# A two-layer model's state-space scan on one core: transposed windows cut by DMA, residual added on TensorE, the last chunk's work spread over batches 1 to 4

### What does this kernel compute?

```
X_main = silu(conv(Xn @ W_up1.T));  pp = X_main @ W_ll.T + b_ll
delta  = softplus(pp[..., :D]);  Bm, Cm = pp[..., D:D+N], pp[..., D+N:]      # D = 256, N = 16
A_bar  = exp(delta * A);  U = X_main * zoh * delta * Bm
H = A_bar_t * H + U_t;  y_t = sum_n C_t[n] * H[:, n]                          # per token t
Y_proj = (Y_ssm * silu(Xn @ W_up2.T)) @ W_down.T + b_down
x = x + (xn + Y_proj) + ffn(xn)
```

### Which lines change?

Three DMAs for each half of the rows bring the windows of a batch from `xm` into `xw` (two buffers), so ScalarE's copy goes and `turn` becomes one full transpose for each window and half. In batches 0 to 5 TensorE adds the residual into the projection's bank, and ScalarE copies the bank out. VectorE's four `last_steps` go from batch 0 to step 11 of batches 1 to 4, and ScalarE's exponentials and logarithms of that chunk from batch 0 to batch 1. The last tie counts, and batch 0's preparation, take other places in TensorE's order; two matmuls stand ahead of the first batch; the weights of two experts load in batch 5.

```diff
-                    if b == 0 and s < 12:
+                    if b == 0 and s < 4:
                         dve.wait_ge(S["dve_link"], link.n)
-                        if s < 4:
-                            add_log(2 + s)
-                        elif s >= 8:
-                            last_steps(s - 8)
-                        dve_at["steps" if s > 3 else "logs"] = link.n
+                        add_log(2 + s)
+                        dve_at["logs"] = link.n
+                    if 0 < b < 5 and s == 11:
+                        dve.wait_ge(S["dve_link"], link.n)
+                        last_steps(b - 1)
+                        dve_at["steps"] = link.n
...
-                    if s == 14 and b > 0:
+                    if s == 14 and b == NB - 1:
                         residual(b - 1, bank[6])
...
+            def windows(b):
+                if b > 0:
+                    sp.wait_ge(S["xw_in"], b * 96)
+                of = xm[:, :, b * L:(b + 1) * L]
+                to = xw[:, b % 2, :, :, :, :]
+                for q in range(WN):
+                    for j in range(2):
+                        first = int(q + j == 0)
+                        at = STARTS[q] + P * j - 1
+                        sp.dma_start(to[:, :, q, j, first:WK], of[:, :, at + first:at + WK]).then_inc(S["xw_in"], 16)
...
-                    for j in range(2):
-                        at = STARTS[q] + P * j
-                        m = pe.matmul(o[64 * j:64 * j + 64, :], xcur[:, h, at:at + 64], ident[:, :], start=True, stop=True,
-                                      skip_group_check=True)
+                    m = pe.transpose(o, xw[:, b % 2, h, q, :, :].rearrange("p j c -> p (j c)"), ident[:, :])
...
+                adds = b < NB - 2
...
+                    if adds:
+                        pe.matmul(o[:, c * P:(c + 1) * P], ident[:, :], acc[:, 2 * b + c, :], start=True, stop=False)
...
-                if g == 52:
+                if g == 50:
                     count_ties(0)
                     count_ties(1)
-                if g == 55:
+                if g == 52:
                     count_ties(2)
...
+            for _ in range(2):
+                pe.matmul(bank[5][:, :], ident[:, :], ident[:, None, :].broadcast_to([P, 4, P]), start=True, stop=True)
             for b in range(NB):
                 main(b, b % 2, b < NB - 1)
...
-                nc.scalar.activation(xcur[:, :, 1:1 + L], xm[:, :, bass.ds(b * L, L)], ACT.Copy).then_inc(S["xcur_ready"], 1)
...
+            def summed_out(b):
+                act.wait_ge(S["dn_ready"], b + 2)
+                nc.scalar.activation(acc[:, 2 * b:2 * b + 2, :].rearrange("p t d -> p (t d)"), bank[6][:, 0:L], ACT.Copy
+                                     ).then_inc(S["dn_evac"], 1)
...
+                    if b > 1 and s == 5:
+                        summed_out(b - 2)
...
-                    if not later(b, 1):
-                        if s == 0:
-                            size_parts(NC - 1)
-                        if s == 1:
+                    if b == 0 and s == 0:
+                        size_parts(NC - 1)
+                    if b == 1:
+                        if s == 3:
                             size_exps(NC - 1)
                         if s == 7:
                             logarithms((6, 7))
```

More of the change, by code:

```diff
@@ L111, in layer_pair @@
         bands = [xnTw[:, :], hb[:, 1936:1936 + 4 * GW]]
-        xcur = sb("xcur", [P, NH2, XW])
+        xw = sb("xw", [P, 2, NH2, WN, 2, 64])
         bcur = sb("bcur", [BG, XW])
@@ L125, in layer_pair @@
         brow = sb("brow", [P, P])
-        ekt = sb("ekt", [P, SLOTT * E1])
+        ekt = dga[:, 0:SLOTT * E1]
         blank = sb("blank", [P, ROW1])
@@ L226, in layer_pair @@
         ys = w1f[:, 4 * P:8 * P].rearrange("p (k d) -> p k d", k=4)
-        xsT = sb("xsT", [P, 2, P])
+        xsT = dga[:, SLOTT * E1:SLOTT * E1 + 2 * P].rearrange("p (a d) -> p a d", a=2)
         w1s = xm[:, 0, 0:2 * HID].rearrange("p (a h) -> p a h", a=2)
@@ L272, in layer_pair @@
                  "ps_ready ps_free psd_ready psd_free ab_ready scanned dw_ready c_out c_in00 c_in01 c_in10 c_in11 z_pool z_dve y_done "
-                 "bw_done bd_in0 bd_in1 xcur_ready rest_ready sp_ps sp_free pro_x pro_xe pro_bt pro_bte bd_ready ld_p brow_ps brow_sb bias_in dg_ready "
+                 "bw_done bd_in0 bd_in1 xw_in rest_ready sp_ps sp_free pro_x pro_xe pro_bt pro_bte bd_ready ld_p brow_ps brow_sb bias_in dg_ready "
                  "cb_ready m_ready t1_ready yg_ready dn_ready dn_evac "
@@ L928, in _ @@
             sp.dma_start(rows.rearrange("(p t) r -> p t r", p=P)[:, :, 0:P], xn[:, :, :]).then_inc(S["rows_x"], 16)
-            sp.wait_ge(S["pool_link"], 3)
+            def windows(b):
[8 more added lines that the diff above has]
+                        sp.dma_start(to[:, :, q, j, first:WK], of[:, :, at + first:at + WK]).then_inc(S["xw_in"], 16)
+            sp.wait_ge(S["pool_link"], 4)
+            sp.wait_ge(S["psd_free"], 4 + 2)
+            for b in range(2):
+                windows(b)
             for e in range(E0):
@@ L978, in c_spread @@
                                  ).then_inc(S[f"c_in{par}{k}"], 16)
+                if b + 2 < NB:
+                    windows(b + 2)
             c_spread(0)
@@ L982, in _ @@
             sp.dma_start(rows.rearrange("(p t) r -> p t r", p=P)[:, :, P:ROW], gts[:, :, :]).then_inc(S["rows_g"], 16)
[L984 to L988, removed]
+            for b in range(1, NB):
                 c_spread(b)
+                if b == 5:
+                    sp.wait_ge(S["dve_link"], dve_at["steps"])
+                    for e in range(2):
+                        weights(e)
             sp.wait_ge(S["z_pool"], by_pool(6, 15))
@@ L1127, in turn @@
                     o = M0[:, q * DI + h * P:q * DI + (h + 1) * P] if q < 2 else M1[:, h * P:(h + 1) * P]
-                    for j in range(2):
-                        at = STARTS[q] + P * j
-                        m = pe.matmul(o[64 * j:64 * j + 64, :], xcur[:, h, at:at + 64], ident[:, :], start=True, stop=True,
-                                      skip_group_check=True)
+                    m = pe.transpose(o, xw[:, b % 2, h, q, :, :].rearrange("p j c -> p (j c)"), ident[:, :])
                 return m
             def pro1a(b):
-                pe.wait_ge(S["xcur_ready"], b + 1)
+                pe.wait_ge(S["xw_in"], (b + 1) * 96)
                 if b > 0:
@@ L1153, in pro1b @@
                 for h in range(NH2):
-                    pe.matmul(M1[:, L:2 * L], wbc[:, h, :], xcur[:, h, 1:1 + L], start=(h == 0), stop=(h == NH2 - 1),
+                    pe.matmul(M1[:, L:2 * L], wbc[:, h, :], xm[:, h, b * L:(b + 1) * L], start=(h == 0), stop=(h == NH2 - 1),
                               skip_group_check=True)
@@ L1185, in down @@
                     pe.wait_ge(S["pro_xe"], min(b + 3, NB))
+                adds = b < NB - 2
+                if b == 0:
+                    pe.wait_ge(S["bias_in"], 1)
                 for c in range(2):
+                    if adds:
+                        pe.matmul(o[:, c * P:(c + 1) * P], ident[:, :], acc[:, 2 * b + c, :], start=True, stop=False)
                     for j in range(2):
-                        m = pe.matmul(o[:, c * P:(c + 1) * P], yg[:, j, c * P:(c + 1) * P], wdn[:, j, :], start=(j == 0), stop=(j == 1))
+                        m = pe.matmul(o[:, c * P:(c + 1) * P], yg[:, j, c * P:(c + 1) * P], wdn[:, j, :],
+                                      start=(j == 0 and not adds), stop=(j == 1))
                 m.then_inc(S["dn_ready"], 1)
@@ L1370, in widen @@
                     m.then_inc(S["psd_ready"], 1)
-                    if j == NC - 1 and q == 0:
+                    if j == NC - 1 and q == 1:
                         pe.wait_ge(S["rows_x"], 16)
@@ L1376, in widen @@
                         pro1b(0)
-                    if j == NC - 1 and q == 1:
-                        pro2(0)
             def steps(j):
@@ L1396, in steps @@
                     m.then_inc(S["sp_ps"], 1)
+                    if j == NC - 1 and h == 0:
+                        pro2(0)
             for j in range(NC):
@@ L1796, in main @@
                         if s == 10 and e == 0:
-                            act.wait_ge(S["dve_link"], dve_at["steps"])
+                            act.wait_ge(S["dve_link"], dve_at["placed"])
                             nc.scalar.activation(stairs[:, :, P], iota_p[:, 0:NT], ACT.Copy, scale=0.0, bias=-1.0)
@@ L1804, in main @@
                             stair(e, (s - 10) % 16 * 2 + t)
+                    if b > 1 and s == 5:
+                        summed_out(b - 2)
                     if more:
-                        if s == 2:
-                            rows_now(b + 1)
                         if s == 13:
@@ L1848, in _ @@
                         nc.scalar.activation(gate[:, h, j * CH:(j + 1) * CH], bank[q][:, :], ACT.Silu).then_inc(S["psd_free"], 1)
-                    if j == NC - 1 and q == 0:
```

(15 more changed lines are left out.)

### What does the profiler show before the change?

One profiled execution on the slowest core, in us unless ns is written; L12 is line 12 of the kernel. 1 busy time (PEld: TensorE's weight loads), 2 busy tenths in 40 slices (PEclk: granted clock), 3 DMA queues, 4 the chain that ended last, 5 costly groups with the idle time before them and its releaser, 6 DMA issues.

```text
span 561.4 us, 14195 instructions
## 1 busy us (share of the span) xinstructions
PE 501.7 (89%) x4743; PEld 359.5 (64%) x4744; DVE 405.5 (72%) x1007; ACT 326.6 (58%) x794; POOL 366.9 (65%) x333
## 2 busy tenths in 40 slices
PE   2999987869999999999899999896799899999980
PEld 0733445546667676666566776453567899999970
DVE  6456649898989999999982345588676766666664
ACT  2687679757898988987234335056755444444420
POOL 3278685778799999999786777602667145455550
PEclk9999996879999999999999999997999899999995
DMA  7899923070642615527526546797111222222107
GB/s 222 141 181 346 295 90 90 8 289 5 218 137 94 229 20 219 148 100 245 170 58 178 175 151 204 214 369 259 44 47 55 53 52 57 61 60 54 50 10 224
DMA packets 70639, 78.93 MB, mean 141 GB/s; under 512 B 18225, under 2 KB 56232, under 8 KB 67642
## 3 DMA queue, kind: packets, MB, share of 16 engines
q1 hardware_dynamic: 63850, 65.28, 37.4%
q0 software_dynamic: 5392, 11.76, 8.5%
q10 hardware_dynamic: 1344, 1.18, 0.7%
HBM read 56.65 MB, written 22.59 MB: 141 GB/s over the span
## 4 chain that ended last, share of the span: by engine, by line
PE 72%; DVE 14%; DMA 4%; issue 4%; ACT 3%; POOL 1%; SPq 1%; DVEq 0%; POOLq 0%; ACTq 0%
PE banks L1203 10%; PE banks L1213 10%; PE banks L1667 9%; PE banks L1654 8%; PE banks L1430 5%; PE banks L1290 5%; PE banks L1364 3%; DVE arena L571 3%; PE banks L1130 2%; PE banks L1394 2%; PE banks L1450 2%; PE banks L1507 2%; PE banks L1154 1%; DVE hbuf L769 1%; PE banks L1188 1%
## 5 line engine op out<-in xcount | busy, mean ns | idle before, releaser
L2117 POOL TENSOR_TENSOR arena<-arena,bd 128x512 f32<-128x512 f32 x121 | 153.5, 1296 | 26.2 <-DVE arena L571 20.4
L571 DVE TENSOR_TENSOR_SCAN arena<-banks,arena 128x256 f32<-128x256 f32 x256 | 154.9, 668 | 10.0 <-PE banks L1203 9.9
L1791 ACT ACTIVATE arena<-delta,nega 128x256 f32<-128x256 f32 x256 | 109.8, 497 | 29.1 <-PE banks L1213 20.2
L2213 POOL DMA_INDIRECT pair_rows<-w1b,xnT x48 | 50.1, 1044 | 58.3 <-DVE w1b L858 51.2
L1667 PE MATMUL banks<-arena,hbuf 128*128 x384 | 54.7, 285 | 0.7 <-issue 0.2
L1654 PE MATMUL banks<-xsT,xm 128*128 128x128 f32 x384 | 51.1, 276 | 0.8 <-DVE acc L832 0.8
L1667 PEld LDWEIGHTS banks<-arena,hbuf 128*128 128x128 f32 x384 | 46.5, 191 | 3.5 <-issue 2.0
L1654 PEld LDWEIGHTS banks<-xsT,xm 128*128 128x128 f32 x384 | 46.6, 192 | 1.4 <-DVE acc L832 1.0
L1203 PE MATMUL banks<-xnT,xnw 44*128 44x172 f32 x384 | 39.8, 343 | 6.0 <-DVE arena L571 3.4
L2161 POOL DMA_INDIRECT expert_rows<-gate,zbuf x32 | 35.2, 1099 | 14.8 <-issue 8.8
L1879 ACT ACTIVATE hbuf<-banks,colv 128x512 f32<-128x512 f32 x32 | 22.0, 688 | 37.5 <-PE banks L1290 36.8
(11 more groups left out here) (313 smaller groups left out, 989.7 us busy)
## 6 DMA issues: line engine op xcount, KB each, us to landing
bd<-c_rows SPq DMA_DIRECT2D x16, 1024.0 KB, 9.1
expert_rows<-blank SPq DMA_DIRECT2D x8, 1024.0 KB, 9.1
xnT<-expert_rows SPq DMA_DIRECT2D x4, 1024.0 KB, 5.1
bd<-in_w SPq DMA_DIRECT2D x4, 1024.0 KB, 13.9
arena<-in_w SPq DMA_DIRECT2D x4, 1024.0 KB, 14.2
slots_in<-blank POOLq DMA_DIRECT2D x1, 3120.0 KB
xnT<-slots_in SPq DMA_DIRECT2D x48, 65.0 KB
xnw<-expert_rows SPq DMA_DIRECT2D x3, 1024.0 KB
```

Source lines behind the costliest of these rows:

```text
L571: m = V.tensor_tensor_scan(ring[:, s, r, :], dw_view(s)[:, 2 * (s % 2) + r, :], ring[:, s, r, :], 0.0, ALU.add, ALU.mult)
L1791: m = nc.scalar.activation(ring[:, s, r, :], delta[:, half(s), bass.ds(b * L, L)], ACT.Exp, scale=negs[:, half(s), n:n + 1])
L2117: nc.gpsimd.tensor_tensor(ring[:, s, :, :], ring[:, s, :, :], c_view(par, s), ALU.mult).then_inc(S["z_pool"], 1)
L2213: nc.gpsimd.indirect_dma_start(out=yd, out_offset=bass.IndirectOffsetOnAxis(ap=xs[:, u, P:P + 1].bitcast(I32), axis=0), in_=ys[:, u % 4, : ...
```

### How long did it take before?

| | us |
|---|---|
| median of three | 564.65 |
| lowest, highest | 562.90, 569.03 |
| profiled execution, its time | 563.26 |
| profiled execution, its span | 561.4 |
| busy: PE, DVE, ACT, POOL | 501.7, 405.5, 326.6, 366.9 |
| chain that ended last: PE, DVE, DMA | 72%, 14%, 4% |

### What happened to the run time?

Slower: a run takes 0.89% more time than it did.

| | before | after |
|---|---|---|
| median, us | 564.94 (19 runs) | 569.48 (19 runs) |
| lowest to highest, us | 559.0 to 569.03 | 563.54 to 575.73 |
| profiled execution, span | 561.4 | 568.1 |
| chain that ended last: PE, DVE | 72%, 14% | 69%, 19% |

The ratio of after to before is 1.0089, 95% interval 1.006 to 1.0117: 0.9% slower where 1.3% faster was forecast. The ratio leaves out executions in a slower state, so it is not quite that of the two medians.

What follows compares the result with a forecast made beforehand. TensorE was taken to set the pace in middle batches (22.98 us), VectorE close behind at 21.38 us. The terms -8 - 2 + 3 - 1 = -8 us, shaded to -7, gave 557.5 us, range 551 to 566.

Steps and rivals of the forecast that it cites:

- the price of the moved operations in their new place: Batches 1 to 4: VectorE gets 2.34 us more, 23.3 us, above TensorE; 0.8 us a batch comes back, 3 us in all.
- The clock: Batch 0's first half runs at a granted clock of 0.67; read as part of why that batch is longer.
- The forecast's strongest way to the other side: VectorE's step 11 burst stalls fills in four batches, +9 us, with two other parts: about 571.5 us; slower 0.08.
- the added matmuls: In the slower case, the added residual matmuls cost TensorE 0.55 us in six batches, +3 us.
- a batch 0 that gives back only 5 us: In the slower case, batch 0 is held by ScalarE and gives back only 5 us.
- the band within 1%: Whole kernel: a time within 1% of before, chance 0.34; faster by over 1% had 0.58.
- Batch 0 was to be about 8 us shorter: Batch 0: VectorE's four pairs, 8.8 us, and the logarithms' table loads leave it, about 8 us saved.
- The logarithms' two table loads: Batch 0: the logarithms' table loads were to be gone from it, as part of its about 8 us.
- Another 2 us: Ahead of the batches: earlier tie counts and a warmer TensorE should give 2 us.
- TensorE's balance: Transposes save TensorE 0.7 us, the added residual in the projection loses 0.55 us: slightly better.
- the three last batches together: Batches 5 to 7, where VectorE does not bound, keep something of TensorE's gain, 1 us together.

### Why was the prediction wrong?

The main cause of the outcome is the place to which VectorE's last-chunk operations were moved, step 11 of batches 1 to 4. There GpSimd has two or three multiplications left to do; the first of VectorE's two operations ended only when these were done (0.3 to 0.6 us behind the last of them, in all four batches), and TensorE, which in these batches of the kernel before was busy for all but 0.1 us, stands idle and twice falls to half its clock. Batches 1 to 4 took 16.54 us more than before. With the operations left out there they took 89.8 instead of 107.75 us and the kernel 0.982 of the time of the kernel before; with them in place but GpSimd's three multiplications cut to 8 columns they took 89.9 us, and the kernel 0.984.

- The step that failed is the price of the moved operations in their new place: the forecast had 0.8 us a batch come back, 3 us in all, and it was 16.54 us. It took the durations that the operations had in batch 0 (1.81 to 2.34 us a pair) and laid them against the slack of VectorE's and TensorE's busy time in a middle batch. Two things were wrong in it. The durations of batch 0 already held a wait for GpSimd, one multiplication at a time; in the middle batches GpSimd is busy for 22.46 of 22.98 us and has two or three left when a pair begins, and the pairs took 4.02, 2.78, 4.18 and 3.08 us. Free of it they take 0.76, 1.29, 1.28 and 1.29. And a wait in one place is not spread over a batch's slack: it stops TensorE by 2.21, 0.98, 2.45 and 1.28 us.
- The clock was left out of what comes back. It was read in batch 0 of the kernel before (0.67, over the first 11 of that batch's 33 us; the whole had 0.78) and counted as a gain there, but not asked of the new waits. With dummy matmuls in the waits the clock stayed at 1.00 and the four batches fell by 8.1 us, so this is about half of the loss.
- The forecast's strongest way to the other side, that the pairs stall the fills in four batches by 9 us, was the right kind of event; it had a chance of 0.08 for slower by more than 1%, and no clock in it. Its other two parts, the added matmuls as a loss of 3 us and a batch 0 that gives back only 5 us, did not happen. The measured 0.9% lies in the band within 1%, which had 0.34, but not by a way that the forecast described.
- Batch 0 was to be about 8 us shorter and was 10.66, from 33.06 to 22.40. With VectorE's operations and ScalarE's part put back there it took 30.75 us, so moving them away is worth 8.35 us there and the size was right; the other 2.3 us come from the rest of the change. The logarithms' two table loads, of 1.28 us each, were not gone from that stretch as argued: they came at 111.85 and 114.31 us, still in it, but TensorE was busy throughout.
- Another 2 us were to come ahead of batch 0, from earlier tie counts and a warmer TensorE. It was 2.0 (1.5 to 3.4 in the other changed kernels), but the size came out by luck. The last tie count ends at 78.5 instead of 85.4 us, much more than 2 us earlier; but the two matmuls that were to warm TensorE stand in the chain with 3.71 us, almost all of it at half clock, and the fills behind them still ran at half clock. No run leaves these matmuls out.
- TensorE's balance held about: six full transposes and the added residual left batch 5 0.35 us shorter, where the three last batches together were to keep 1 us. In the other changed kernels batch 5 took between 0.36 us less and 0.26 us more than before.

To the end of batch 5 the account closes: -2.0 - 10.66 + 16.54 - 0.35 = 3.5 us. The profiled execution was 6.7 us longer, and the other 3.2 us lie in the stretch behind, where these seven kernels' profiled executions took between 318 and 325 us, the kernel before the least, in no order that goes with the change; they are not put down to it. Of the 3.2 us 1.7 are one group of 16 matmuls, some 150 us behind the batches measured here, that took 3.75 us at a granted clock of 0.50 where the kernel before took 2.02 at 1.00; the same group was slow in three of the other changed kernels and not in two, and what decides it is open. Putting the operations and ScalarE's part back into batch 0 gave 562.6 us and a ratio of 0.9984 (0.9928 to 1.0041): the loss is gone, but a gain of the rest, 5 us in that trace by the end of batch 5, is not shown by the times.

On the collision the Trainium skill, in "SBUF — State Buffer", section "Who interferes with whom", says that a VectorE operation with two inputs in SBUF contends with a GpSimd one that reads SBUF, that `tensor_scalar` can contend too in a two-port mode, and that whoever issues first holds the port pair for the whole instruction while the other fully blocks. The traces agree that it blocks, but differ on how long, and the measurement decides: with the pairs split, one `tensor_scalar` that took 0.68 us some 9 us later took 4.35 us, outlasted by three multiplications that all began after it, and in the changed kernel the first one was outlasted by three of which two began after it. It was not always so: six of the split operations began with one multiplication running and only one to come, and five of them were through in 0.68 to 0.95 us while GpSimd was held up instead. GpSimd's spans are rough in a profile, but the ends fit in both kernels: 130.06 and 130.35, 129.43 and 129.73 us.

On the clock the Trainium skill, in "TensorE: Matmul & The Clock Gate", section "What's actually happening", says that the throttled state is the default and activity releases it. The traces agree as to direction: the fills went from 1.15 to 2.09 us each after idle times of 2.21 and 2.45 us, and stayed at 1.15 where dummy matmuls filled part of the waits.

### What carries over to other kernels?

Work that moves from one stage to another does not keep its duration: look at which engine it meets in the new place, and for VectorE operations from SBUF to SBUF, such as these, read on GpSimd's timeline there how many of its operations are still to come, not its busy share. Where TensorE sets the pace, price a new wait of 2 us with the clock that may follow it, here about as much again, and ask first whether something can fill the wait. Splitting the pair did not make VectorE's part cheaper (15.1 us for 14.1 in sum); most of its operations were cheap (0.68 to 0.95 us) only where GpSimd had no more than one multiplication to come, and not in every such place.

### What did the runs show that was not expected?

- One VectorE operation of 128x512 took 4.35 us when GpSimd had three multiplications of about 1.25 us each to do, and 0.68 us some 9 us later, when it had one running and one to come.
- Idle times of TensorE of 2.21 and 2.45 us in otherwise full batches were followed by some 10 and 14 us at half clock, and with the pairs split 2.54 and 2.43 us by a shorter time (granted clock 0.93 and 0.88 over the batch, for 0.82 and 0.78); idle times of 0.98 and 1.28 us by none.
- Two matmuls of 512 columns in fp32, put there to keep TensorE warm, took 3.35 to 3.78 us in the six kernels that have them. In three of these the fills right behind them ran at full clock or nearly (1.15 to 1.26 us), in three at half (2.09 us), though the kernels are the same up to there.
- A group of 16 matmuls far behind the changed stages took 3.75 us at half clock in four of the six changed kernels and 2.02 us in the others and before.
